# A four-layer Mamba tower with experts: 64 instead of 128 moving columns in three of its products

### Which function is being tuned?

```python
def _mamba_layer(x, inw, convw, convb, xpw, dtw, dtb, A_log, Dp, outw):
    xz = einsum('btd,ed->bte', x, inw)            # in_proj: 192 -> 2 x 384
    xin, z = split(xz, 2, axis=-1)
    xc = convb                                    # causal conv, 4 taps over the 16 tokens
    for k in range(4):
        xc = xc + pad(xin)[:, k:k + Tn, :] * convw[:, k]
    xc = silu(xc)
    dbl = einsum('bti,ei->bte', xc, xpw)          # x product: 384 -> 12 + 16 + 16
    dt, Bs, Cs = split(dbl, [12, 28], axis=-1)
    dt = softplus(einsum('btr,dr->btd', dt, dtw) + dtb)      # dt_proj
    A = -exp(A_log)
    dA = exp(einsum('btd,dn->btdn', dt, A))       # 16 states
    dBu = (dt * xc)[..., None] * Bs[:, :, None, :]
    # h = dA_t * h + dBu_t ; y = sum over the states of h * C_t
    ...
    y = y + xc * Dp
    y = y * silu(z)
    return einsum('bti,ei->bte', y, outw)

for l in range(4):
    x = layernorm(_mamba_layer(x, ...)) * g[l] + b[l] + x
```

### What does the change do?

The xin half of in_proj, the x product and dt_proj take 64 moving columns (NTOK); z still takes 128 (PAD). xc and dtlow lose their upper 64 columns, and with them one memset at the start; the wait for the memsets counts one less. dt_proj's three outputs lie side by side in the bank.

```diff
-        xc = sb("xc", [128, C, PAD])
+        xc = sb("xc", [128, C, NTOK])
...
-        dtlow = sb("dtlow", [128, PAD])
+        dtlow = sb("dtlow", [128, NTOK])
...
-        dt_in = psX2[:, 0:C * PAD].rearrange("p (c n) -> p c n", c=C)[:, :, 0:NTOK]
+        dt_in = psX2[:, 0:C * NTOK].rearrange("p (c n) -> p c n", c=C)
...
-                    pe.wait_ge(pads_set, 3)
+                    pe.wait_ge(pads_set, 2)
 
-                def in_half(l, dst, e, k):
-                    return pe.matmul(dst, inw_sb[:, l % 2, k, e * 128:(e + 1) * 128], xT[:, l, k, :],
+                def in_half(l, dst, e, k, cols):
+                    return pe.matmul(dst, inw_sb[:, l % 2, k, e * 128:(e + 1) * 128], xT[:, l, k, 0:cols],
                                      start=(k == 0), stop=(k == 1))
...
-                        mm = in_half(l, xin_bank[c][:, 0:PAD], c, k)
+                        mm = in_half(l, xin_bank[c][:, 0:NTOK], c, k, NTOK)
...
-                            mm = in_half(l, psZ[:, c * PAD:(c + 1) * PAD], C + c, k)
+                            mm = in_half(l, psZ[:, c * PAD:(c + 1) * PAD], C + c, k, PAD)
...
-                        mm = pe.matmul(psB[:, 1, 0:PAD], xpw_sb[:, l, c, :], xc[:, c, :], start=(c == 0), stop=(c == C - 1),
+                        mm = pe.matmul(psB[:, 1, 0:NTOK], xpw_sb[:, l, c, :], xc[:, c, :], start=(c == 0), stop=(c == C - 1),
                                        skip_group_check=True)
...
-                        mm = pe.matmul(psX2[:, c * PAD:(c + 1) * PAD], dtw_sb[:, l, c * 128:(c + 1) * 128],
+                        mm = pe.matmul(psX2[:, c * NTOK:(c + 1) * NTOK], dtw_sb[:, l, c * 128:(c + 1) * 128],
                                        dtlow[:, :], start=(c == 0), stop=(c == C - 1), skip_group_check=True)
...
-                dve.memset(xc[:, :, NTOK:PAD], 0.0).then_inc(pads_set, 1)
```

More of the change, by code:

```diff
@@ L406, in b_tokens @@
                         for h in range(2):
-                            mm = pe.matmul(bT_out[h * NTOK:(h + 1) * NTOK, :], xc[:, c, 0:NTOK], b_weights(l, c, h),
+                            mm = pe.matmul(bT_out[h * NTOK:(h + 1) * NTOK, :], xc[:, c, :], b_weights(l, c, h),
                                            start=(c == 0), stop=(c == C - 1), skip_group_check=True)
@@ L664, in silus @@
                         act.wait_ge(conv[3], C * l + c + 1)
-                        act.activation(xc[:, c, 0:NTOK], acc[:, c, :], ACT.Silu).then_inc(xc_done, 1)
+                        act.activation(xc[:, c, :], acc[:, c, :], ACT.Silu).then_inc(xc_done, 1)
                     act.wait_ge(z_mm, l + 1)
@@ L823, in x_proj_out @@
                     dve.wait_ge(xp_mm, l + 1)
-                    dve.tensor_copy(dtlow[0:RANK, 0:NTOK], psB[0:RANK, 1, 0:NTOK]).then_inc(dtlow_done, 1)
+                    dve.tensor_copy(dtlow[0:RANK, :], psB[0:RANK, 1, 0:NTOK]).then_inc(dtlow_done, 1)
                 def split_parts(l):
@@ L969, in _ @@
                     dve.wait_ge(dt_done, l + 1)
-                    dve.tensor_tensor(u[:, :, :], dt[:, :, :], xc[:, :, 0:NTOK], ALU.mult).then_inc(u_done, 1)
+                    dve.tensor_tensor(u[:, :, :], dt[:, :, :], xc[:, :, :], ALU.mult).then_inc(u_done, 1)
                     dve.wait_ge(u_done, l + 1)
@@ L1132, in skip_term @@
                     pool.wait_ge(xc_done, C * (l + 1))
-                    pool.tensor_tensor(xd[:, :, :], xc[:, :, 0:NTOK],
+                    pool.tensor_tensor(xd[:, :, :], xc[:, :, :],
                                        sm_sb[:, l, :, SM_DP:SM_DP + 1].to_broadcast([128, C, NTOK]),
```

### What does the profiler show before the change?

One profiled execution on the slowest core, in us unless ns is written; L12 is line 12 of the kernel. 1 busy time (PEld: TensorE's weight loads), 2 busy tenths in 40 slices (PEclk: granted clock), 3 DMA queues, 4 the chain that ended last, 5 costly groups with the idle time before them and its releaser, 6 DMA issues.

```text
span 120.3 us, 2603 instructions; the slowest of 8 cores (119.3 to 120.3 us)
## 1 busy us (share of the span) xinstructions
PE 107.3 (89%) x908; PEld 80.0 (66%) x908; DVE 80.5 (67%) x220; ACT 69.7 (58%) x188; POOL 50.6 (42%) x67
## 2 busy tenths in 40 slices
PE   6989978988997898997989889798989999999960
PEld 2349857875886787596788669688854424747830
DVE  5727879973749997483999627699915589634121
ACT  0454789924679990658997076899413345428010
POOL 5002299874139981415998061799600000000000
PEclk9999999999999999999999999999999999999995
DMA  3899999100029999999999999999700000000000
GB/s 97 204 219 186 246 253 222 32 0 3 5 57 275 228 207 204 264 255 264 222 259 269 219 241 212 222 231 225 194 8 0 5 0 0 0 5 0 0 0 16
DMA packets 8068, 16.70 MB, mean 139 GB/s; under 512 B 1948, under 2 KB 4440, under 8 KB 8056
## 3 DMA queue, kind: packets, MB, share of 16 engines
q1 hardware_dynamic: 7112, 16.19, 58.0%
q10 hardware_dynamic: 944, 0.35, 1.4%
HBM read 16.49 MB, written 0.05 MB: 137 GB/s over the span
## 4 chain that ended last, share of the span: by engine, by line
PE 49%; issue 14%; POOL 12%; DVE 8%; ACT 7%; DMA 5%; ACTq 2%; POOLq 0%
PE psY L480 19%; PE psY L615 7%; DMA selc<-in_sel_dram 5%; DVE acc L819 5%; POOL dtA L1097 4%; PE psO L489 4%; POOL hs L1106 3%; PE psY L526 3%; POOL Bd L1089 3%; PE psB L595 2%; PE psC L595 2%; PE psC L375 2%; POOL xd L1133 2%; ACT dA L697 2%; PE psX L606 2%
## 5 line engine op out<-in xcount | busy, mean ns | idle before, releaser
L480 PE MATMUL psY<-hs,ident 128*128 128x192 f32 x128 | 23.2, 334 | 1.7 <-POOL hs L1106 1.6
L480 PEld LDWEIGHTS psY<-hs,ident 128*128 128x128 f32 x128 | 20.4, 189 | 4.0 <-POOL hs L1106 3.6
L1106 POOL TENSOR_TENSOR hs<-hs,Cb 128x384 f32<-128x384 f32 x20 | 19.5, 998 | 1.4 <-DVE hs L867 1.4
L691 ACT ACTIVATE dA<-dt,na_sb 128x60 f32<-128x60 f32 x72 | 17.7, 329 | 0.0
L1097 POOL TENSOR_TENSOR dtA<-dt,na_sb 128x384 f32<-128x384 f32 x20 | 16.7, 862 | 0.2
L526 PE MATMUL psY<-zeros 128*128 128x512 bf16 x35 | 10.8, 450 | 1.0 <-DVE zeros L927 1.0
L711 ACT ACTIVATE squares<-psO 64x192 f32<-64x192 f32 x4 | 1.3, 324 | 16.1 <-PE psO L489 16.1
L697 ACT ACTIVATE dA<-dtA 128x360 f32<-128x360 f32 x20 | 10.0, 502 | 0.4
L615 PE MATMUL psY<-wo_sb,hs 128*64 128x192 f32 x96 | 8.5, 329 | 0.0
L773 ACT ACTIVATE dA<-hb 128x384 f32<-128x384 f32 x8 | 4.1, 522 | 6.4 <-DVE hb L1008 6.2
L867 DVE TENSOR_TENSOR_SCAN hs<-dA,psX 128x384 f32<-128x384 f32 x8 | 7.5, 940 | 0.0
(11 more groups left out here) (173 smaller groups left out, 233.9 us busy)
## 6 DMA issues: line engine op xcount, KB each, us to landing
wo_sb<-in_wo_dram SPq DMA_DIRECT2D x8, 576.0 KB, 17.5
wia_sb<-in_wi_dram SPq DMA_DIRECT2D x8, 288.0 KB, 15.4
inw_sb<-in_in_w_dram SPq DMA_DIRECT2D x3, 576.0 KB, 5.9
bi_sb<-in_bi_dram SPq DMA_DIRECT2D x2, 768.0 KB
wib_sb<-in_wi_dram SPq DMA_DIRECT2D x16, 96.0 KB, 15.8
outw_sb<-in_out_w_dram SPq DMA_DIRECT2D x4, 288.0 KB, 5.1
xpw_sb<-in_xp_w_dram SPq DMA_DIRECT2D x4, 192.0 KB
wia_sb<-in_wi_dram SPq DMA_DIRECT2D x8, 96.0 KB, 15.4
```

The lines of the kernel that those rows point to most:

```text
L480: mm = pe.matmul(y_in, ident[:, :], by_state(unit(hs, i), i)[:, :, n, :], start=False, stop=last, skip_group_check=True)
L691: a = act.activation(seqs(by_state(unit(dA, i), i)[:, c, n, :])[:, :, 1:T], seqs(dt[:, c, :])[:, :, 1:T], ACT.Exp, scale=na_sb[:, l, c, U0 ...
L1106: pool.tensor_tensor(by_state(unit(hs, i), i), by_state(unit(hs, i), i), Cb[:, U0[i]:U0[i] + n, :].unsqueeze(1).to_broadcast([128, C, n, N ...
```

### How long did it take before?

| what | before |
|---|---|
| time, median of 3 runs | 122.36 us (122.26 to 122.99) |
| time of the profiled execution | 122.36 us |
| its span (slowest core, first to last instruction) | 120.3 us |
| spans of the 8 cores | 119.3 to 120.3 us |
| mean granted TensorE clock of the cores | 0.990 to 1.000 |
| TensorE busy, matmul | 107.3 us, 89% |
| VectorE busy | 80.5 us, 67% |
| ScalarE busy | 69.7 us, 58% |
| GpSimd busy | 50.6 us, 42% |

### What was predicted before the run?

It took the chain of waits through VectorE's conv, GpSimd's Bd and dtA and the y sums as the bound; 0.2 to 0.3 us saved per layer, four layers, about 0.9 us, gave 121.5 us, 8 in 10 between 120.6 and 122.5 us.

### Faster or slower?

Slower: a run takes 5.3% more time than it did.

| what | before | after |
|---|---|---|
| median time | 122.46 us (122.26 to 122.99, 4 runs) | 129.5 us (128.63 to 132.18, 4 runs) |
| ratio to before, 95% interval | | 1.0529 (1.0449 to 1.0609) |
| time of the profiled execution | 122.36 us | 128.63 us |
| its span | 120.3 us | 126.5 us |
| spans of the 8 cores | 119.3 to 120.3 us | 120.3 to 126.5 us |

The account below looks back on a forecast made before the run.

Parts of the forecast that it names:

- The clock as the way to the other side: TensorE's granted clock: one or two layers at 1.2 GHz would make about 125 us; slower by over 1% got 0.11.
- a window of 2 us with TensorE busy for only 1.41 us at full clock: Stretch of 55 to 57 us: clock granted in full (1.00) although TensorE was busy for 1.41 of 2 us.
- the 2.87 us of sums of y double: y sums on TensorE: in a layer run at 1.2 GHz, their 2.87 us and more would double.
- 0.05 us saved in each pass: TensorE passes of xin, x product and dt_proj: 0.055 to 0.065 us at 64 columns, about 0.11 at 128.
- twelve passes of 6 columns in 0.52 us: TensorE passes, 0.04 us each, read as showing that weights don't hold up a pass at 64 columns.
- 0.2 to 0.3 us on the path of each layer, 0.9 us in all: Chain of waits: saving forecast per layer, over four layers about 0.9 us, giving 121.5 us.
- The first xin block: Four xin passes on the path (0.70 us) in each layer, to give back 0.1 to 0.2 us.
- the x product 0.1 us: Last two x product passes in each layer give 0.1 us; dtlow, B and Bd come earlier by that.
- dt_proj off the path: dt_proj's six passes (0.94 us) shrink by 0.3 us, but dtA can't use it: GpSimd is at Bd until 56.67 us.

### Why was the prediction wrong?

- **What costs the time.** The main cause is TensorE's clock. With the change it fell from 1.00 to 0.50, for 3.4 to 13.7 us at a time, in 30 of 40 core executions (8 cores, five executions), starting about 1 to 2 us behind the first xin pass of a layer or about 6 us behind it, at the wait for u; a layer with a 10.2 us fall took 23.89 us in place of 20.22 us. The metric is the slowest of eight cores, and in all five executions that was a core with a mean clock of 0.87 to 0.91; the two such cores of the profiled execution had two falls of 10.2 us each. So the kernel took 129.5 us. That the missing columns bring the falls on is shown on one chip: with xin alone at 64 columns 20 of 40 core executions lost clock, with the x product and dt_proj alone 22 of 32, in the kernel before 1 of 104. Products of zeros alone, five per layer in the two stretches where falls had begun, took the changed kernel to 122.7 us with no falls in 80 core executions, although all its passes still moved 64 columns and it had more work to do. That run was on another chip than these counts, so how much of the step to none is due to the place of the products is not shown apart from the chip; on the first chip four per layer, none of them ahead of xin, had brought 125.72 us and 15 of 48.
- **The clock as the way to the other side.** The prediction named it, priced it at about 125 us for one or two layers, and gave 0.11 to a slowdown. It named the right engine state, but the weight, the size and the work that it slows were wrong. The failed step was to read a window of 2 us with TensorE busy for only 1.41 us at full clock as a sign of margin. The second kind of fall begins at the end of that very stretch of the layer. In the 1.75 us ahead of a fall TensorE was busy for all 1.75 us, and so it was in the same place of the kernel before, which kept its clock. Busy time does not tell what keeps the clock; a pass with half the columns counts as busy for as long, 0.275 us a record, and the next still starts 0.11 us behind it. The step on what doubles failed too: the prediction had the 2.87 us of sums of y double, but in none of the 13 falls of the profiled execution did they run at half clock. What slowed was the z products (2.38 us against 1.50 us), the x product, dt_proj (1.54 us against 0.94 us) and what follows up to the outer products. The Trainium skill (TensorE: Matmul & The Clock Gate, What's actually happening) says that the array's clock is gated by recent activity, with 1.2 and 2.4 GHz as its two states; the trace agrees, with 0.50 and 1.00 as the levels, though the busy share of the profile did not tell when it would fall.
- **0.05 us saved in each pass.** Wrong, and it is the root of the matter. Twelve z passes at 64 columns took 1.45 us against 1.50 us at 128, and dt_proj's six 0.88 us against 0.94 us: about 0.05 us for the whole group. It comes from the second pass of a group, which starts 0.05 us sooner behind the first; all later ones stay 0.11 us apart. The row taken as proof that weights don't hold up a pass, twelve passes of 6 columns in 0.52 us, has weights of 64 columns and starts its passes in pairs, 0.06 us from pair to pair; the passes of the change have weights of 128. The Trainium skill (TensorE: Matmul & The Clock Gate, LDWEIGHTS (loading the stationary operand)) puts a load at its columns divided by 1.2, in ns, so 107 ns for 128 by its estimate; the trace agrees at full clock, with 0.11 us from pass to pass at 64 and at 128 moving columns alike. By that rule the zero columns were free. At half clock passes of 64 columns started 0.21 us apart, where that rule gives 107 ns too, so there the measurement decides.
- **0.2 to 0.3 us on the path of each layer, 0.9 us in all.** Mis-sized: it was 0.14 us in a layer that kept its clock (20.22 against 20.36 us). The first xin block was to give 0.1 to 0.2 us and the x product 0.1 us; each gave about 0.05 us, and dt_proj, which was to give nothing, 0.05 us too. With xin alone at 64 columns such a layer took 20.31 us, with the x product and dt_proj alone 20.25 us. At full clock a gain does exist: with the x product and dt_proj at 64 columns, xin at 128 and three products of zeros at the wait for u, the kernel took 121.99 us, a ratio of 0.9962 (0.9947 to 0.9977).
- **dt_proj off the path.** The prediction held that GpSimd's Bd ends with the softplus (56.67 and 56.66 us), so that dtA could not use an earlier dt. It could, by a little: dtA started 0.08 us after the softplus ended in both kernels, and its distance from the start of Bd went from 0.90 to 0.85 us. This is small only because dt_proj's six passes shrank by 0.06 us and not by 0.3 us.
- **Which columns matter.** The xin products alone at 64 columns gave 127.23 us and 20 of 40 core executions with falls; the x product and dt_proj alone gave 124.35 us and 22 of 32, with short falls. z alone at 64 columns, as many columns as xin, gave 122.68 us and 2 of 80. The norm stretch ahead of xin and the wait for u behind dt_proj move few columns, and it is next to them that the padding was needed. That z is spared because it lies between these is the reading that fits all runs; it was not shown by moving z. Left open too is why falls behind xin last 10 us and more in the changed kernel (with four products of zeros added per layer two of four lasted 3.4 us) and those at the wait for u 3.4 us, and why some cores have none.

### What carries over to other kernels?

Before taking columns away from a product, look at what spaces its passes: where float32 weights of 128 columns are loaded for every pass, 64 or 128 moving columns take the same 0.11 us here, and only the second pass of a group comes 0.05 us sooner. Such free columns may be what holds TensorE's clock, above all next to stretches with few columns; the busy share doesn't show it, so look at the granted clock of every core. If they are to go, put filler (products of zeros) into the waits beside them: here three products of zeros in a wait of TensorE turned a loss of 1.0% into a gain of 0.4%, each measured against the kernel before, on two different chips.

### What did the runs show that had not been expected?

- TensorE can be busy for 1.75 of 1.75 us and lose its clock right after, while the kernel before, busy for as long in the same place, kept it.
- The falls came in a few lengths, 3.4, 10.2 and 13.7 us, and on the same kernel some cores had none: 119.5 to 120.3 us without, up to 130.2 us with them.
- Twelve passes take 1.45 us at 64 columns and 1.50 us at 128.
- A fall at the wait for u began when TensorE had stood idle for 0.3 us; the kernel before stands idle in the same wait for as long and longer (0.7 us) at full clock.
